# Moving three matmuls from ahead of a low pass into its middle

## The edit

The low pass of a step is cut into two halves of eight matmuls each. The three matmuls by A, for the z of the step before, are issued between the halves; before, they were issued ahead of both. Each half still waits for its half of x_low, and the last matmul of the second half tells that z is done.

```diff
-            def low_pass(t, s, at):
-
-                for k in range(KB):
-                    if k % (KB // 2) == 0:
-                        pe.wait_ge(x_split, t * 2 + (1 + 2 * k // KB))
+            def low_pass(t, s, at, half):
+
+                pe.wait_ge(x_split, t * 2 + (1 + half))
+                for k in range(half * KB // 2, (half + 1) * KB // 2):
                     xs = x_low[s][:, k * P:(k + 1) * P]
                     last = nc.tensor.matmul(z_ps[s][:], xs, w_high[:, ds(at + k * NC, NC)],
                                             start=False, stop=(k == KB - 1))
-                last.then_inc(gemm_done, 1)
+                return last
...
             def step(t, s):
                 at = high_passes(t, s)
+                low_pass(t, s, at, 0)
                 by_a(t - 1, t * 2)
-                low_pass(t, s, at)
+                low_pass(t, s, at, 1).then_inc(gemm_done, 1)
```

## The computation

```python
def _L0_cond_ref(x, condition, weights):
    W = weights[condition]
    return jnp.einsum('bct,bcd->bdt', x, W)

def _L1_cond_ref(x, weight, adapter_ids):
    w = weight[adapter_ids]
    return jnp.einsum('bsi,boi->bso', x, w)

x = x + _L0_cond_ref(x, itok_B_0_15, L0_cond_weights)
x = x + _L1_cond_ref(x, L1_cond_weight, itok_B_3_7)
return x
```

## Baseline

| | |
|---|---|
| median of three runs | 1533.56 us |
| lowest and highest | 1533.41 and 1533.66 us |
| span of the profiled execution | 1532.7 us |
| TensorE busy | 1489.7 us (97%) |
| VectorE busy | 1012.1 us (66%) |
| GpSimd busy | 968.6 us (63%) |
| ScalarE busy | 503.3 us (33%) |
| DMA | 261.26 MB, 170 GB/s |

### One profiled run, no edit

The page is one execution under the profiler, slowest core; times in us unless marked ns, Lnnn a source line. Parts: engine busy times, 40 slices in busy tenths (PEclk is TensorE's granted clock), DMA queues, the critical chain, the costliest instruction groups (busy, mean ns, idle before and its releaser), DMA issues.

```text
span 1532.7 us, 28812 instructions
## 1 busy us (share of the span) xinstructions
PE 1489.7 (97%) x6534; PEld 1227.5 (80%) x6535; DVE 1012.1 (66%) x617; ACT 503.3 (33%) x778; POOL 968.6 (63%) x650
## 2 busy tenths in 40 slices
PE   2799999999999999999999999999999999999998
PEld 1688788888888888887888888888888888888887
DVE  5979752859597693293958878257677797528521
ACT  2322333333333333333333332332333333333332
POOL 2576666666676766666566666667666667566653
PEclk9999999999999999999999999999999999999999
DMA  8989885889798896596979989569798998848543
GB/s 161 196 186 205 174 188 119 177 179 188 161 198 184 173 212 149 122 188 148 207 159 204 190 181 202 132 144 191 166 185 187 187 203 183 178 110 180 120 112 88
DMA packets 280411, 261.26 MB, mean 170 GB/s; under 512 B 17748, under 2 KB 197972, under 8 KB 280404
## 3 DMA queue, kind: packets, MB, share of 16 engines
q10 hardware_dynamic: 110592, 176.21, 50.0%
q1 hardware_dynamic: 169812, 84.97, 31.1%
HBM read 227.56 MB, written 33.55 MB: 170 GB/s over the span
## 4 chain that ended last, share of the span: by engine, by line
PE 86%; DMA 8%; ACTq 2%; issue 1%; DVE 1%; ACT 1%; POOL 1%; SPq 0%; DVEq 0%; POOLq 0%
PE z_ps L542 27%; PE z_ps L533 27%; PE z_ps L532 27%; DMA a_full<-in_L_cond_weights 6%; PE out_ps L554 2%; PE out_ps L551 2%; PE out_ps L552 2%; ACTq L160 1%; DMA w_nat<-in_L_cond_weight 1%; ACTq L149 1%; DVE w_turn L427 0%; POOL a_full L218 0%; DMA x_nat<-in_x 0%; ACT x_high L258 0%; DVE w_nat L420 0%
## 5 line engine op out<-in xcount | busy, mean ns | idle before, releaser
L532 PE MATMUL z_ps<-w_high,x_high 128*128 x2032 | 790.4, 389 | 0.0
L533 PE MATMUL z_ps<-w_low,x_high 128*128 x2032 | 790.4, 389 | 0.0
L207 POOL TENSOR_TENSOR x_low<-x_turn,x_high 128x1024 fp32r<-128x1024 f32 x256 | 667.0, 2626 | 22.8 <-ACT x_high L258 22.8
L437 DVE STREAM_TRANSPOSE x_turn<-x_nat 128x1024 f32<-128x1024 f32 x258 | 306.0, 1222 | 466.4 <-DMA x_nat<-in_x 463.8
L542 PE MATMUL z_ps<-w_high,x_low 128*128 x2032 | 481.4, 389 | 0.0
L533 PEld LDWEIGHTS z_ps<-w_low,x_high 128*128 128x128 f32 x2032 | 381.4, 188 | 79.2
L532 PEld LDWEIGHTS z_ps<-w_high,x_high 128*128 128x128 f32 x2032 | 381.4, 188 | 79.2
L542 PEld LDWEIGHTS z_ps<-w_high,x_low 128*128 128x128 f32 x2032 | 381.4, 188 | 79.2
L218 POOL TENSOR_TENSOR a_full<-a_full,ident 128x128 f32<-128x128 f32 x128 | 74.3, 581 | 338.4 <-DMA a_full<-in_L_cond_weights 338.4
L258 ACT ACTIVATE x_high<-x_turn 128x1024 fp32r<-128x1024 f32 x256 | 257.4, 1060 | 17.7 <-DVE x_turn L437 17.5
L474 DVE TENSOR_TENSOR w_low<-w_turn,w_high 128x2048 fp32r<-128x2048 f32 x76 | 252.1, 3317 | 2.6
(11 more groups left out here) (69 smaller groups left out, 190.5 us busy)
## 6 DMA issues: line engine op xcount, KB each, us to landing
x_nat<-in_x ACTq DMA_DIRECT2D x512, 256.0 KB, 5.2
w_nat<-in_L_cond_weight SPq DMA_DIRECT2D x320, 256.0 KB, 7.7
out<-out_sb ACTq DMA_DIRECT2D x128, 256.0 KB, 6.1
a_full<-in_L_cond_weights ACTq DMA_DIRECT2D x128, 64.0 KB, 5.1
x_nat<-in_x SPq DMA_DIRECT2D x4, 256.0 KB, 4.9
ids_row<-in_itok_B SPq DMA_DIRECT2D x1, 16.0 KB
cond_i<-in_itok_B SPq DMA_DIRECT2D x1, 0.5 KB
```

Source lines behind the costliest of these rows:

```text
L207: nc.gpsimd.tensor_tensor(x_low[s][:, half], x_turn[:, half], x_high[s][:, half], ALU.subtract)\
L437: nc.vector.transpose(x_turn[:].rearrange("p (k a c) -> p k a c", a=QUAD, c=SQ)[:, blocks], x_nat[:].rearrange("p (a k c) -> p k a c", a=Q ...
L532: nc.tensor.matmul(z_ps[s][:], xs, w_high[:, ds(at + k * NC, NC)], start=(k == 0), stop=False)
L533: nc.tensor.matmul(z_ps[s][:], xs, w_low[:, ds(at + k * NC, NC)], start=False, stop=False)
```

## Expected

The prediction took TensorE to bound the kernel where the change acts. From 1533.56 us it took 1.8 for the first two loop steps and 0.9 for the later loss, giving 1530.8 us, between 1528.4 and 1533.4.

## Timing with the edit

Run time stayed within half a per cent, down by 0.15%.

The changed kernel takes 1531.19 us (median of 19 runs, 1529.59 to 1531.95); the kernel before, timed beside it, takes 1533.41 us (19 runs, 1532.28 to 1534.70). The ratio is 0.9985, with a 95% interval of 0.9979 to 0.9992: faster by 2.2 us or 0.15%. The span of the profiled execution went from 1532.7 to 1530.1 us.

A forecast was written before the change was run, and what follows sets the result against it.

The forecast's parts named there:

- TensorE sets the time and the change adds no work: From 1000 to 1400 us TensorE is always busy, 0.2265 us per matmul; the change neither adds nor removes an instruction.
- ScalarE's copies keep their times where they set the pace: First two loop steps: if copies come at the same times, TensorE has 1.81 us less to do behind the last.
- this gain lasts: Behind the first two loop steps: their gain enters the sum as 1.8 us, with nothing taken off for later steps.
- the later loss: From 500 to 1000 us, where 1.7 us are lost: short enough to vanish in part, about 0.9 us.
- The rival: ScalarE's out_ps copy comes 1.81 us later; 0.05 us reaching TensorE in 127 steps gives about 1537 us; slower: chance 0.05.

## Review

### Why the prediction was right in time, and what it left out

The main cause of the outcome is cover for a late z, that is, matmuls that TensorE can do while z is not ready. TensorE is the limit, and in the kernel before it loses time in the loop only where the three matmuls by A come up before z of the step before is ready. Eight matmuls of the low pass, 1.81 us, now run while z is being made. From 60 to 1500 us TensorE did 6325 matmuls before and 6335 after, and ten matmuls of 0.2265 us are 2.3 us; the kernel went from 1533.41 to 1531.19 us. With A loaded one step earlier and the order left alone it took 1528.41 us and did 6354 matmuls in that stretch, and with both 1526.76 us and again 6354: once z is on time, the order brings nothing there. With the three matmuls eight places sooner than before, the kernel took 1535.99 us; that has the sign of less cover, but in its trace about 1.4 us went to a stretch with the granted clock at 0.50, so it doesn't measure the cover.

That waits for a late z were the loss, and that the order covers them, is shown; how the size of the gain comes about is followed matmul by matmul in one execution of each kernel, and part of it stays open (below).

Point by point:

- **That TensorE sets the time and the change adds no work: right.** Where nothing waits, from 1000 to 1400 us, it does 1766 matmuls before and 1767 after.
- **That ScalarE's copies keep their times where they set the pace, at the first two steps of the loop, and 1.81 us are gained: right at the second.** z_high of the second group by A starts at 72.36 us before and 72.30 after, behind an a_high that waits 6 us for a late A. Its last matmul starts at 74.37 and 74.31 us, with sixteen matmuls of the low pass behind it before and eight after: 1.81 + 0.06 = 1.87 us ahead.
- **That this gain lasts: the step that failed.** The forecast took the place behind the three matmuls as free, and put nothing in its sum for it. The next step's first matmul doesn't start until TensorE's instruction stream has passed the wait for z_low, branched back and loaded two registers, 2.45 us at the loop's back edge. In the changed kernel z_low ends at 74.26 us, the branch stands at 74.5, the two loads at 75.0 and 75.7, and the matmul at 76.69. With sixteen matmuls and one by A behind that wait, 17 x 0.2265 = 3.85 us, this was hidden; with eight, 9 x 0.2265 = 2.04 us, it isn't. Two of the next steps' starts (76.69 and 100.19 us) gave back 0.34 + 0.40 of the 1.87 us, and a further 0.21 us went at 144 to 158 us. So by this count the cover gained is 3.85 - 2.45 = 1.40 us and not 1.81, an estimate; at the first of these places 1.87 - 0.34 = 1.53 us were left. At 690 us the changed kernel's matmuls are 0.93 us ahead, about half of the 1.81 us that the forecast had.
- **That the later loss vanishes in part, 0.9 us: right in sign, too small.** By the starts of the groups by A, the changed kernel gains 1.18 us near 700 us and 0.30 + 0.21 us at 898 and 956 us, 1.69 us together, where the kernel before loses 1.6 us and the changed one nothing. The sum from the traces is 1.87 - 0.34 - 0.40 - 0.21 + 1.69 = 2.6 us, the difference of the two spans (the timed medians differ by 2.2). The forecast's 1.8 was 0.9 and its 0.9 was 1.7: two mis-sized terms that nearly cancel, and by that luck 1530.8 us came so near to 1531.19. (Its own sum, 1533.56 - 1.8 - 0.9, is 1530.86.)
- **How much of the 1.69 us is cover stays open.** Near 700 us A itself also came at another time: it was used by GpSimd at 698.39 us before and at 693.80 us after, its load having been issued at 689.02 and 686.35 us. A load that took less long by itself would do the same, and nothing that was run separates the two.
- **The rival, ScalarE's later copy of out_ps holding up a_high and z: right as a path, without effect at this size.** ScalarE's wait for out_ps rose from 434.6 to 682.1 us, and no wait of TensorE followed from it. It shows at one place and with a larger move: with the three matmuls behind the whole low pass, the last a_high stands behind the last copy of out_ps, and the last group by A waits 2.2 us instead of 0.7.

The limit on the far side, what must still be done behind the wait for z_low, explains why more of the same fails. With the three matmuls behind all sixteen of the low pass the kernel took 1534.28 us, 3.1 us more than the change. It never waited for z at these matmuls in the loop and lost 4.6 us at six first matmuls of a step instead, each 2.4 us (1.9 us away from the back edge) behind the end of z_low. With z on time the same place took 1528.08 us, with no such gap. With the two register loads doubled, the changed kernel took 1534.81 us, and 2.45 us became 3.78: the two loads added are 1.33 us of its instruction stream. Why three of those six places (217, 842 and 959 us) had so late a z, where the changed kernel lost nothing, was not settled; at 217 and 842 us, too, z_high stood behind an a_high that waited over 6 us for A.

The Trainium skill (Perfetto Trace Analysis, section Sequencer Loop) says that a sequencer pushes engine instructions into a queue and starts control instructions itself, in the order in which it reads them. The gaps ahead of a step's first matmul fit that: loads that are read behind the wait for z_low added their full 1.33 us behind it. The same page's timeline of a TensorE instruction (section Tensor Engine Instruction) lets the sequencer go on while a pushed matmul waits for its semaphore. In these traces the branch and the loads behind the wait for z_low didn't run before its end at 74.26 us, though eight matmuls stood in between; here the measurement decides.

### What to carry to other kernels

Work that waits for another engine has cover on both sides: the matmuls ahead of it cover a late input, and those behind it cover what the instruction stream must still do, here 2.45 us of waiting, branching and register loads before the next step. Place it so that neither side falls below its need, and price the far side before moving anything. If the waiting is the latency of a small load, issue that load one step earlier: here it brought 4.8 us where the best order tried alone brought 2.2, and both together 6.5.

### What the runs showed of the hardware

- Two register loads more per step on TensorE lengthened its instruction stream by 1.33 us, 0.67 us each, of which the load proper is 0.30 us. They showed only where the stream had no lead: behind a late z_low, the first matmuls of seven steps of 127 came late.
- From the end of a late z_low to the first matmul of the next step it was 2.4 to 2.5 us across the loop's back edge, at eight places in two kernels, with eight matmuls in between or none. Within the body it was 1.9 us at the one place where it could be read, so that the back edge takes 0.5 us more; its branch instruction alone has 0.25 us.
- A 64 KB load of A can be late by a lot in a crowded stretch: issued at 689.02 us, it let GpSimd go on at 698.39 us, 9.4 us later, against a median of 5.1 us from issue to landing over the kernel's 128 loads of A. The core's DMA moved 170 GB/s on average.
